# Gate-major GRUs, the edge GRU in one block with the score chain and the first row scores, and the node GRU in one block with the unit vectors

## The chip, the cores and the metric

The kernel runs on one core of a Trainium2 chip. A core has a matrix engine (TensorE, PE in the rows), VectorE (DVE), ScalarE (ACT), GpSimd (POOL) and SyncE (SP), which here only issues transfers. The time is the device time of one execution in microseconds (us), lower is better. A kernel is timed in several executions and the median counts.

## What is computed

Four graph layers on 4096 nodes with 128 channels, each followed by a residual sum and a layer norm. The change touches the second layer and the entry of the third; what they compute is this (the kernel's inputs `adj` and its transpose in blocks, `adjT`, hold 64 MB each):

```python
# second layer: dn = de = diag(adj); A = adj with a zero diagonal
ns = A @ x                                             # "node sums"
edge_output = gru_cell(ns, x, edge_Wih, edge_Whh, edge_bih, edge_bhh)
for each of 3 heads:                                   # "GAT"
    hW = h @ W
    hp, hm = (A > 0) @ hW, (A < 0) @ hW                # "mask sums"
    e = leaky_relu(concat(hp, hm) @ a)                 # score of every node
    att = softmax(where(A > 0, e[None, :], -9e15)) * A
    edge_support += att @ hW / 3
node_output = gru_cell(edge_support, x, node_Wih, ...)
x = layernorm(x + de[:, None] * edge_output + dn[:, None] * node_output)
# third layer
y = norm(x);  S = exp(8 * tanh(x @ x.T / (y @ y.T) * b / 8)) * adj
x = layernorm(x + (S / S.sum(-1)) @ x @ W.T + bias)

def gru_cell(x, h, Wih, Whh, bih, bhh):
    ir, iz, inn = split(x @ Wih.T + bih); hr, hz, hn = split(h @ Whh.T + bhh)
    r = sigmoid(ir + hr); z = sigmoid(iz + hz); n = tanh(inn + r * hn)
    return (1 - z) * n + z * h
```

## The kernel before

All data is float32 but for score pieces kept as sums of bfloat16 parts. Nodes are taken in 32 tiles of 128 (NT = 32), and for the GRUs in 8 groups of 4 tiles (512 columns). The program is a row of blocks; in a block each engine has its own list of instructions and the engines meet only at semaphores, and between blocks all engines wait for each other (a barrier). The stages, in order:

1. Layer 0 and the projections (up to about 390 us), untouched.
2. **Sums** (L775 and L782). For each tile, PE makes the node sums with fp32 products (L775) and then the mask sums from a bfloat16 mask that DVE writes (L761). 32 tiles.
3. **Score block.** A chain of small DVE operations (L819 to L865) turns the mask sums into scores, their bfloat16 parts and thresholds in `pcol`; PE transposes them (L876 to L889).
4. **Edge GRU block.** Nodes lie on partitions. SP loads weights and biases, then three broadcast rows `ebc` of 2 MB, then row 0 of `adj`. For each group PE transposes four tiles of source and hidden state (L518, L519), ACT copies them (L551, L552), PE makes the gates (L530 to L534), DVE adds the bias (L573) and mixes (L589 to L605), ACT has the tanh (L559, L562).
5. **GAT block.** POOL turns a row of `adj` (2 MB) into a mask in four pieces (L1223). DVE sets its diagonal (L1038) and makes three row scores per tile, one per head (L1049, one instruction over 4096 columns plus its maximum). ACT sums their exponentials (L1172). POOL splits the maxima (L1245, L1235, L1237), PE transposes them, and then per tile come 12 steps: PE exponents (L1122), ACT exp (L1196), DVE weighs with the adjacency block (L1067), PE weighted sum (L1132). DVE clears the block's diagonal (L109) once a tile. POOL also scales the denominators (L1252, `thrice`), from which DVE has the reciprocal (L1075), and adds the three heads (L1257, L1259). DVE makes the scores of tile t+2 while it weighs tile t, and POOL the mask of tile t+3. Rows 0 and 1 have to be scored before the first weighing, and row 2's mask right after the first one.
6. **Node GRU block** (L518 to L605 again, with other buffers), which loads support, x and edge output in 256 KB pieces; then bn_stats (L611) and the layer norm of all tiles at once.
7. **Unit vectors** and the cosine loop: normalise (L1630, L1677), transpose (L1559), x times W2 (L1570), and from L1578 on the cosine tiles: PE cosines, ACT tanh and exp, DVE weighs (L1738), PE weighted sum (L1589), DVE finishes the tile. The last layer (L1616) follows without a gap.

In each block the order on an engine is the order in which its code is written. `next_layer()` is a short step of all engines between layers.

## Time and profile before

| | us |
|---|---|
| median of the runs (2786.51 to 2788.43, 3 runs) | 2787.47 |
| the profiled execution, its own time | 2789.35 |
| its span, first to last instruction | 2787.6 |

| stage in the trace | from | to |
|---|---|---|
| sums | 391 | 651 |
| score block and edge GRU | 655 | 760 |
| GAT, up to the second weighing of tile 0 | 763 | 819 |
| GAT, the loop | 819 | 1726 |
| node GRU, layer norm, unit vectors, up to the first weighted sum of the cosine loop | 1735 | 1861 |
| cosine loop and last layer | 1861 | 2787 |

The profiled execution is 1.9 us above the median and its span 1.75 us below its own time. Over the whole span PE is busy 91%, DVE 59%, ACT 46% and POOL 26%. Such shares are means over stages with different limits, so each stage has to be read alone. A row of the trace gives a start, a duration, the engine, the line in the kernel, output <- input, and in brackets how long the engine was idle before it and what released it.

### The profile page before, as it was taken

The numbers are of one execution on the slowest core, as the hardware profiler recorded it, in microseconds if no ns is written. First come the engines' busy times: TensorE is split into PE (matmuls) and PEld (weight loads), VectorE is DVE, ScalarE is ACT, GpSimd is POOL, SyncE is SP. The second block draws the span as 40 slices with busy tenths as digits, with TensorE's granted clock in tenths as the row PEclk, the third lists the DMA queues.
The fourth block names the chain that finished last, engine by engine and source line by source line (L and its number), as shares of the span: only waits on it lengthen the run. The fifth ranks groups of instructions, "written<-read, shape, count | busy, mean of one in ns | idle before, by whom it ended". The sixth has DMA issues, their size and how long they took to land. (4 is left out here: it accounts for less than half of the span.)

```text
span 2787.6 us, 56918 instructions
## 1 busy us (share of the span) xinstructions
PE 2523.4 (91%) x23725; PEld 2474.9 (89%) x23725; DVE 1651.9 (59%) x2502; ACT 1294.4 (46%) x1426; POOL 735.1 (26%) x748
## 2 busy tenths in 40 slices
PE   4899899995629999999999997859999999999999
PEld 3889879995529999999999997759999999999999
DVE  5884323323869999999999994754444442001334
ACT  4763130001248888888888883255555551000000
POOL 2552000000086676767766650000000000000000
PEclk8999989997969999999999999879999999999999
DMA  9595457762233434343434330234334436787885
GB/s 374 226 338 212 154 202 268 255 257 81 98 138 145 163 136 169 123 182 123 179 126 156 150 123 25 82 153 147 131 145 150 151 139 228 297 293 292 303 307 190
DMA packets 54512, 516.57 MB, mean 185 GB/s; under 512 B 6497, under 2 KB 16257, under 8 KB 24193
## 3 DMA queue, kind: packets, MB, share of 16 engines
q1 hardware_dynamic: 49456, 512.81, 49.1%
q10 hardware_dynamic: 4944, 2.25, 0.3%
q8 instruction: 73, 1.20, 0.2%
q14 instruction: 39, 0.31, 0.0%
HBM read 506.50 MB, written 8.54 MB: 185 GB/s over the span
## 5 line engine op out<-in xcount | busy, mean ns | idle before, releaser
L1132 PE MATMUL banks<-hW,wgt 128*128 128x128 f32 x6144 | 770.8, 279 | 0.0
L1132 PEld LDWEIGHTS banks<-hW,wgt 128*128 128x128 f32 x6144 | 718.2, 192 | 0.0
L1223 POOL TENSOR_SCALAR row<-row 128x1024 f32<-128x1024 f32 x128 | 462.7, 3631 | 118.2 <-POOLq L919 106.7
L1067 DVE SCALAR_TENSOR_TENSOR wgt<-banks,at 128x1024 f32<-128x1024 f32 x384 | 451.8, 1213 | 29.1 <-ACT banks L1196 28.9
L1049 DVE CUSTOM_DVE_ANT_0 score<-row,ebc 128x4096 f32<-128x4096 f32 x96 | 425.0, 4430 | 6.7 <-ACT score L1172 6.7
L1196 ACT ACTIVATE banks<-banks 128x1024 f32<-128x1024 f32 x384 | 382.0, 1007 | 100.9 <-PE banks L1122 97.2
L1172 ACT ACTIVATE score<-score,stats 128x4096 f32<-128x4096 f32 x96 | 355.6, 3704 | 26.9 <-DVE stats L1049 26.9
L1738 DVE TENSOR_TENSOR wgt<-expd,blk 128x1024 f32<-128x1024 f32 x128 | 156.8, 1225 | 261.6 <-ACT expd L1655 235.8
L1122 PE MATMUL banks<-mrow,prow 128*128 128x128 bf16 x3072 | 236.4, 220 | 28.1 <-DVE wgt L1067 27.5
L1589 PE MATMUL banks<-xw_ones,wgt 128*128 128x129 f32 x2048 | 257.3, 278 | 3.6 <-DVE wgt L1738 3.6
L1578 PE MATMUL banks<-xhT 128*128 (+1 forms) x2048 | 249.2, 275 | 0.0
L1589 PEld LDWEIGHTS banks<-xw_ones,wgt 128*128 128x128 f32 x2048 | 238.3, 191 | 6.7 <-DVE wgt L1738 4.1
L1578 PEld LDWEIGHTS banks<-xhT 128*128 128x128 f32 x2048 | 238.5, 192 | 0.0
L1642 ACT ACTIVATE tnh<-banks,bscale 128x1024 f32<-128x1024 f32 x128 | 142.5, 1113 | 202.6 <-PE banks L1578 202.5
L1122 PEld LDWEIGHTS banks<-mrow,prow 128*128 128x128 bf16 x3072 | 201.3, 99 | 38.9 <-DVE wgt L1067 33.2
L1616 PE MATMUL banks<-xhT,blk 128*128 128x128 f32 x2048 | 228.9, 275 | 0.0
L1616 PE MATMUL banks<-x,blk 128*128 128x128 f32 x2048 | 228.9, 275 | 0.0
L1616 PEld LDWEIGHTS banks<-xhT,blk 128*128 128x128 f32 x2048 | 228.8, 192 | 0.0
L1616 PEld LDWEIGHTS banks<-x,blk 128*128 128x128 f32 x2048 | 228.8, 192 | 0.0
L775 PE MATMUL banks<-x,ebc 128*128 128x128 f32 x1536 | 179.1, 278 | 2.5 <-DVE ebc L109 1.9
L775 PEld LDWEIGHTS banks<-x,ebc 128*128 128x128 f32 x1536 | 175.0, 193 | 3.7 <-issue 3.7
L1754 DVE TENSOR_SCALAR xhT<-banks,coef 128x128 f32<-128x128 f32 x32 | 11.2, 351 | 213.2 <-PE banks L1616 213.2
(270 smaller groups left out, 2582.9 us busy)
## 6 DMA issues: line engine op xcount, KB each, us to landing
blk<-in_adjT_blk_dram SPq DMA_DIRECT2D x64, 2048.0 KB, 7.6
row<-in_adj_dram SPq DMA_DIRECT2D x32, 2048.0 KB, 9.3
at<-in_adjT_blk_dram SPq DMA_DIRECT2D x32, 2048.0 KB, 7.5
blk<-in_adj_cols_dram SPq DMA_DIRECT2D x32, 2048.0 KB, 7.5
ebc<-in_adjT_blk_dram SPq DMA_DIRECT2D x27, 2048.0 KB, 7.6
at_block<-in_adjT_blk_dram SPq DMA_DIRECT2D x18, 2048.0 KB, 7.7
ring_last<-in_adjT_blk_dram SPq DMA_DIRECT2D x8, 2048.0 KB, 7.6
row<-in_adjT_blk_dram SPq DMA_DIRECT2D x7, 2048.0 KB, 8.7
```

The lines of the kernel that those rows point to most:

```text
L775: last = nc.tensor.matmul(ps[:, u % 2, 0:D], ring[u][:, j * P:(j + 1) * P], x[:, j * P:(j + 1) * P], start=(j == 0), stop=(j == NT - 1))
L1049: nc.vector.tensor_tensor_reduce(score_of(u, h), row[:, u * N:(u + 1) * N], ebc[:, h * N:(h + 1) * N], BIG, BIG / 2, ALU.add, ALU.min, nma ...
L1067: nc.vector.scalar_tensor_tensor(out=wgt[q % WGT][:, :], in0=ps[:, 2 * (q % BANKS):2 * (q % BANKS) + 2, :] .rearrange("p a c -> p (a c)"), ...
L1122: last = nc.tensor.matmul(ps[:, 2 * (q % BANKS) + k // 4, (k % 4) * P:(k % 4 + 1) * P], prow[:, j * P:(j + 1) * P], mrow[u][:, h * P:(h + ...
L1132: last = nc.tensor.matmul(ps[:, 6 + u, h * D:(h + 1) * D], wgt[q % WGT][:, k * P:(k + 1) * P], hW[:, (j * HEADS + h) * D:(j * HEADS + h + ...
L1172: nc.scalar.activation(score_of(u, h), score_of(u, h), ACT.Exp, scale=-1.0, bias=nmax[u][:, h:h + 1], accum_out=den[u][:, h:h + 1]).then_i ...
L1196: nc.scalar.activation(at, at, ACT.Exp).then_inc(s_r, 1)
L1223: nc.gpsimd.tensor_scalar(piece, piece, 0.0, None, ALU.is_equal).then_inc(s_mask, 1)
L1578: last = nc.tensor.matmul(ps[:, 2 * (q % 2) + k // 4, (k % 4) * P:(k % 4 + 1) * P], xhT[:, j * P:(j + 1) * P], xhT[:, bass.ts(t, P)], star ...
L1589: last = nc.tensor.matmul(ps[:, 4 + u % 2, 0:XW], wgt[q % 2][:, k * P:(k + 1) * P], xw[:, j * XW:(j + 1) * XW], start=(j == 0), stop=(j == ...
L1616: last = nc.tensor.matmul(ps[:, 6 + u % 2, 0:D], blk[u][:, j * P:(j + 1) * P], operand[:, j * P:(j + 1) * P], start=(j == 0), stop=(j == N ...
L1738: nc.vector.tensor_tensor(wgt[q % 2][:, :], expd[q % 2][:, :], blk[u][:, q * CH:(q + 1) * CH], ALU.mult).then_inc(s_b, 1)
```

## The change

Five things change; the order of the arithmetic within a product stays.

**GRUs with gates on partitions.** A class `Gru` computes each gate transposed: the weights are the stationary side, 512 columns of nodes move. Per group there are 6 products of 512 columns, no transposes of source and hidden state for the edge GRU (x is stored transposed to `xT_spill` in the projections, the node sums are computed transposed as `nsT`), the bias goes in with the tanh on ACT, and DVE has 5 operations of 512 columns.

**Sums.** Per tile the mask sums now come ahead of the node sums. The last two node-sum products (`TAIL = 2`) move out of the loop.

**One block for score chain, edge GRU and first row scores.** It holds the two last node-sum products, the score chain (fewer, wider operations, three scalings moved to ACT), the edge GRU, POOL's masks of rows 0 and 1, and the six row scores of rows 0 and 1, one in each of the GRU's iterations 1 to 6.

**GAT.** On POOL, the adding of the heads and `thrice` each stand one mask later.

**Node GRU, layer norm, unit vectors and x times W2 in the cosine block.** They run as one pipeline over the 8 groups, with unit vectors three groups behind the gates (`LAG = 3`). The inverse roots are a chain on POOL. `next_layer()` stands ahead of it. The scaling of x times W2 is on ACT, and bias2 is added per tile in `finish`.

The core of the diff. The class `Gru`, gates on PE and candidate on DVE:

```diff
+            def gates(self, pe, q):
...
+                nc.tensor.matmul(ps[:, 0, :], w[:, 0:P], self.src(q), start=True, stop=False)
+                nc.tensor.matmul(ps[:, 0, :], v[:, 0:P], self.hid(q), start=False, stop=True).then_inc(self.s_r, 1)
...
+                nc.tensor.matmul(ps[:, 3, :], w[:, 2 * P:3 * P], self.src(q), start=True, stop=True).then_inc(self.s_i, 1)
...
+            def candidate(self, dve, q):
+
+                dve.wait_ge(self.s_tr, q + 1)
+                dve.wait_ge(self.s_hb, q + 1)
+                nc.vector.scalar_tensor_tensor(out=self.hb, in0=self.tr, scalar=1.0, in1=self.hb, op0=ALU.add,
+                                               op1=ALU.mult).then_inc(self.s_c, 1)
+                dve.wait_ge(self.s_c, 3 * q + 1)
+                dve.wait_ge(self.s_i, q + 1)
+                nc.vector.scalar_tensor_tensor(out=self.n, in0=self.hb, scalar=0.5, in1=ps[:, 3, :], op0=ALU.mult,
+                                               op1=ALU.add).then_inc(self.s_v, 1)
```

The end of the sums on PE, and DVE's iterations in the edge block:

```diff
+                            def ending(signed):
+                                for t in range(NT - RING, NT):
+                                    mask_sums(t, t % RING, NT // RING - 1, signed)
+                                    if NT - RING < t < NT - RING + 1 + RING - TAIL:
+                                        node_sums(t - 1, (t - 1) % RING)
...
+                            for q in range(GROUPS):
+                                dve.wait_ge(s_hid[q % 2], 16 * (q // 2 + 1))
+                                edge.candidate(dve, q)
+                                if 1 <= q <= len(EARLY):
+                                    t, h = EARLY[q - 1]
+                                    if h == 0:
+                                        row_diagonal(dve, t, t)
+                                    if t == 0:
+                                        dve.wait_ge(s_ebc[h], 16)
+                                        if h < SLOTS:
+                                            dve.wait_ge(s_ns, NT)
+                                    row_ready(dve, t, h)
+                                    row_scores(t, t, h)
+                                edge.mix(dve, q)
```

POOL's loop body in GAT:

```diff
-                                if not (isinstance(t, int) and t == 0):
-                                    add_heads(t - 1)
-                                for m in range(MASKS):
-                                    if left >= 3:
-                                        pool.wait_ge(s_nm, (t + 2) * HEADS + (m + 1) // 2)
-                                        row_mask(t + 3, 1 - u, m)
-                                    if left and m == 1:
-                                        thrice(t + 1, 1 - u)
...
+                            for m in range(MASKS):
+                                if m == 2 and t >= 1:
+                                    add_heads(t - 1)
+                                if left >= 3:
+                                    pool.wait_ge(s_nm, (t + 2) * HEADS + (m + 1) // 2)
+                                    row_mask(pool, t + 3, 1 - u, m)
+                                if left and m == 2:
+                                    thrice(pool, t + 1, 1 - u)
```

In the cosine block, PE's iterations, DVE's iterations and the added step of `finish`:

```diff
+                        for q in range(GROUPS):
+                            if q + 1 < GROUPS:
+                                turn_support(q + 1)
+                            if q >= LAG:
+                                turn_unit(q - LAG)
+                            pe.wait_ge(s_ete, q + 1)
+                            node.gates(pe, q)
+                            if q >= LAG:
+                                if q == LAG:
+                                    pe.wait_ge(s_w, 32)
+                                weight_unit(q - LAG)
+                            if q >= 1:
+                                turn_back(q - 1)
+                        turn_back(GROUPS - 1)
...
+                        for q in range(GROUPS):
+                            node.candidate(dve, q)
+                            if q >= 1:
+                                residual_in(q - 1)
+                            node.mix(dve, q)
+                            add_edge(q)
+                            if q >= 2:
+                                units(q - 2)
...
+                            nc.vector.tensor_tensor(xt, xt, b2b[:, :], ALU.add).then_inc(s_biased, 1)
+                            dve.wait_ge(s_biased, t + 1)
```

**Where the row scores of rows 0 and 1 stand on VectorE.** Before, they open the GAT block, behind a barrier; L1049 is one score, L1038 the diagonal of the mask:

```order
L1038 TENSOR_TENSOR row<-row,ident 128x128
L1049 ISA score,stats<-row,ebc 128x4096
L1049 ISA stats 128x1
L1049 ISA score,stats<-row,ebc 128x4096
L1049 ISA stats 128x1
L1049 ISA score,stats<-row,ebc 128x4096
L1049 ISA stats 128x1
```

After, they stand in the edge GRU's iterations (L544, L548 the candidate of a group; L554, L557, L560 its mix; L834 the diagonal; L843 a score):

```order
L544 SCALAR_TENSOR_TENSOR region<-region 128x512
L548 SCALAR_TENSOR_TENSOR region<-region,banks 128x512
L834 TENSOR_TENSOR row<-row,ident 128x128
L843 ISA region,stats<-row,ebc 128x4096
L843 ISA stats 128x1
L554 TENSOR_TENSOR region<-region 128x512
L557 SCALAR_TENSOR_TENSOR region<-region 128x512
L560 SCALAR_TENSOR_TENSOR region<-region 128x512
L544 SCALAR_TENSOR_TENSOR region<-region 128x512
L548 SCALAR_TENSOR_TENSOR region<-region,banks 128x512
L843 ISA region,stats<-row,ebc 128x4096
```

A score now stands between the candidate of a group and its mix.

**GpSimd in the GAT loop.** Before, one tile reads (L1245 to L1235 split the maxima, L1257 and L1259 add the heads, L1223 is a quarter of a mask, L1252 is `thrice`):

```order
L1235 CAST mcol<-stats 128x3
L1257 TENSOR_TENSOR es_sum<-es_sum,col 128x128
L1259 TENSOR_TENSOR es_sum<-es_sum,col 128x128
L1223 TENSOR_SCALAR row<-row 128x1024 x2
L1252 TENSOR_SCALAR stats<-stats 128x3
L1223 TENSOR_SCALAR row<-row 128x1024 x2
L1245 TENSOR_SCALAR mcol<-stats 128x36 x3
```

After, with L875 for the mask, L904 for `thrice`, L1273 and L1275 for the heads, L897 for the split:

```order
L887 CAST mcol<-stats 128x3
L875 TENSOR_SCALAR row<-row 128x1024 x2
L1273 TENSOR_TENSOR es_sum<-es_sum,col 128x128
L1275 TENSOR_TENSOR es_sum<-es_sum,col 128x128
L875 TENSOR_SCALAR row<-row 128x1024
L904 TENSOR_SCALAR stats<-stats 128x3
L875 TENSOR_SCALAR row<-row 128x1024
L897 TENSOR_SCALAR mcol<-stats 128x36 x3
```

Two quarters of the mask now stand ahead of the heads, and one more ahead of `thrice`.

**TensorE in the node GRU.** Before, the transposes and gates of the node block run without the unit vectors. After, an iteration from 3 on reads as follows (L1551 turns the support of the next group, L1568 the unit vectors of three groups before, L510 to L521 are the gates, L1578 is x times W2, L1559 turns the GRU's output back):

```order
L1551 MATMUL banks<-ident,blk_0 128x128 x4
L1568 MATMUL banks<-ident,node_xhat 128x128 x4
L510 MATMUL banks<-node_esT,node_wih 128x512
L511 MATMUL banks<-blk_1,node_whh 128x512
L514 MATMUL banks<-blk_1,node_whh 128x512
L517 MATMUL banks<-node_esT,node_wih 128x512
L518 MATMUL banks<-blk_1,node_whh 128x512
L521 MATMUL banks<-node_esT,node_wih 128x512
L1578 MATMUL banks<-w,xhT 128x128 x4
L1559 MATMUL banks<-ident,node_outT 128x128 x4
```

**VectorE in the node GRU.** Its iteration, after (L544, L548 candidate; L1775 to L1785 residual and statistics of the group before; L554 to L560 mix; L1766 edge output; L1796 unit vectors of two groups before):

```order
L544 SCALAR_TENSOR_TENSOR node_work<-node_work 128x512
L548 SCALAR_TENSOR_TENSOR node_work<-node_work,banks 128x512
L1775 SCALAR_TENSOR_TENSOR x<-banks,diag,x 128x128 x4
L1781 BN_STATS stats<-x 128x6 x4
L1785 BN_AGGR moments<-stats 128x2 x4
L554 TENSOR_TENSOR node_work<-blk_1,node_work 128x512
L557 SCALAR_TENSOR_TENSOR node_work<-node_work 128x512
L560 SCALAR_TENSOR_TENSOR node_outT<-node_work 128x512
L1766 TENSOR_TENSOR node_outT<-node_outT,blk_2 128x512
L1796 TENSOR_SCALAR node_xhat<-x,moments,node_roots 128x128 x4
```

The unit vectors end an iteration on VectorE, and the gates of the next one stand behind their transpose on TensorE.

## Rows read from the trace of the kernel before

**Rows 1.** Windows: length, busy PE, PEld, DVE, ACT, POOL, granted clock, DMA share, GB/s.

```profile
391.00:652.00 261.00, 259.79 (x3072) 258.77 (x3072) 79.46 (x63) 14.06 (x64) 0.00 (x0) 0.99 0.61 225
...
819.00:1726.00 907.00, 890.93 (x9285) 880.05 (x9285) 854.96 (x656) 740.03 (x687) 563.62 (x455) 1.00 0.36 137
...
1861.00:2325.00 464.00, 461.90 (x4053) 458.98 (x4054) 199.56 (x356) 259.29 (x253) 0.00 (x0) 1.00 0.39 142
```

**Rows 2.** The same view in short stretches: the granted clock about pauses of TensorE.

```profile
651.40:654.00 2.60, 0.00 (x0) 0.00 (x0) 0.00 (x0) 0.17 (x1) 0.00 (x0) 1.00 0.03 6
654.60:657.00 2.40, 0.00 (x0) 0.00 (x0) 1.62 (x5) 0.00 (x0) 1.10 (x36) 0.50 0.03 7
...
804.80:807.80 3.00, 2.69 (x24) 2.42 (x24) 0.00 (x0) 3.00 (x1) 3.00 (x2) 0.50 0.02 5
808.20:812.00 3.80, 0.00 (x0) 0.00 (x0) 3.58 (x1) 3.80 (x4) 3.80 (x2) 0.92 0.00 0
```

**Rows 3.** Timeline of VectorE: first and last step of the score chain.

```profile
655.24 0.36 DVE L819 TENSOR_TENSOR score_parts<-raw 128x192 f32<-128x192 f32 x1 [17.53 <-PEq L742]
...
672.60 0.15 DVE L865 COPY rem<-rem 128x1 f32<-128x1 f32 x1
```

**Rows 4.** Timeline of TensorE at the start of the edge GRU.

```profile
687.81 0.48 PE L518 MATMUL banks<-ident,ns 128*128 128x128 f32 x1 [8.05 <-DMA edge_braw<-in_edge_b_dram]
...
692.71 1.06 PE L530 MATMUL banks<-edge_wih,edge_srcT 128*128 128x256 f32 x2
693.56 1.06 PE L531 MATMUL banks<-edge_whh,edge_xT 128*128 128x256 f32 x2
```

**Rows 5.** Timeline of VectorE: the second weighing of tile 0.

```profile
819.13 3.46 DVE L1067 SCALAR_TENSOR_TENSOR wgt<-banks,at 128x1024 f32<-128x1024 f32 x3
```

**Rows 6.** Transfers: KB each and us to landing, around the head and over the page.

```profile
ebc<-e_spill SPq DMA_DIRECT2D x3, 2048.0 KB, 14.7
row<-in_adj_dram SPq DMA_DIRECT2D x32, 2048.0 KB, 9.3
```

**Rows 7.** Timeline of VectorE in the GAT loop.

```profile
1057.52 1.13 DVE L109 SCALAR_TENSOR_TENSOR at<-ident,at 128x128 f32 x1
...
1098.02 4.42 DVE L1049 CUSTOM_DVE_ANT_0 score<-row,ebc 128x4096 f32<-128x4096 f32 x1
...
1105.22 0.29 DVE L1038 TENSOR_TENSOR row<-row,ident 128x128 f32 x1 [1.64 <-POOL row L1223]
```

**Rows 8.** Waits from 900 to 1690: engine and line <- releaser, us, times, longest.

```profile
DVE row L1038 <- POOL row L1223: 21.2, 13, 1.6
```

**Rows 9.** Timeline of GpSimd in the GAT loop.

```profile
1063.07 3.42 POOL L1252 TENSOR_SCALAR stats<-stats 128x3 f32<-128x3 f32 x1
...
1086.56 9.53 POOL L1223 TENSOR_SCALAR row<-row 128x1024 f32<-128x1024 f32 x2
```

**Rows 10.** Timeline of VectorE in the node GRU.

```profile
1758.04 0.69 DVE L591 SCALAR_TENSOR_TENSOR node_cand<-node_cand,node_pre 128x512 f32<-128x512 f32 x1
...
1764.32 1.14 DVE L605 SCALAR_TENSOR_TENSOR x<-node_diff,diag,node_edge 128x128 f32<-128x128 f32 x4
1765.49 0.87 DVE L611 BATCH_NORM_STATS2 stats<-x 128x6 f32<-128x128 f32 x4
```

**Rows 11.** Groups by line and form: busy us, mean ns (VectorE's norm, GpSimd's root).

```profile
L134 DVE TENSOR_SCALAR x<-x,moments,rstd 128x128 f32<-128x128 f32 x16 | 4.2, 341 | 0.0
...
L126 DVE BATCH_NORM_AGGREGATE moments<-stats 128x2 f32<-128x6 f32 x32 | 2.2, 149 | 0.0
...
L291 POOL TENSOR_TENSOR root<-root 128x1 f32<-128x1 f32 x32 | 6.5, 203 | 2.7
```

**Rows 12.** Node block's first issue (SP's queue), its first TensorE instruction, the cosine loop's first weighted sum.

```profile
1734.83 0.34 SPq L1442 DMA_DIRECT2D node_wih<-in_node_WihT_dram  x1
...
1743.91 0.45 PE L518 MATMUL banks<-ident,node_support 128*128 128x128 f32 x1 [17.96 <-DMA node_edge<-edge_spill]
...
1861.22 2.05 PE L1589 MATMUL banks<-xw_ones,wgt 128*128 128x129 f32 x16 [1.70 <-DVE wgt L1738]
```

1312 lines of the change are left out of this document (691 added, 621 removed).

## The prediction, made before the changed kernel ran

> **What bounds the kernel now.** I read the windows by stage first [rows 1]. In the sums PE is busy 259.79 of 261 us, in the cosine loop 461.90 of 464, at the full clock in both: these stages move only with PE's work. In the GAT loop PE is busy 890.93 of 907 and DVE 854.96, both nearly full, so there the waits decide. Only two stretches have slack to win: from the end of the sums (651.4) to the second weighing at 819.13 [rows 5], 168 us, and from the node block's first issue (1734.83) to the cosine loop's first weighted sum (1861.22), 126.4 us [rows 12]. Both are chains in which engines take turns.
>
> **The head: sums to second weighing, walked through.** (1) PE now needs a mask before its first product. DVE spends 79.46 us there on 63 operations, 32 of them masks [rows 1], some 2.3 each: the start slips 2.3. (2) The sums cost 259.79/32 = 8.12 a tile, of which about 0.97 are mask products, so a node product is 7.15; two leave the loop, -14.3. The loop ends at 651.4 + 2.3 - 14.3 = 639.4. (3) The next block's first DVE step came 3.8 us after PE's end (655.24) [rows 3]: now 643.0. (4) The two node products stand in that block. After a pause of 3.2 us or less the clock is at half speed [rows 2], and PE, started at 687.81, still spaced equal 256-column pairs by 0.85 at 693.56 [rows 4]; losing half speed for about 4.5 us costs 2.2. The first product ends at 652.5, then three transposes, then the second at 660.6; the small product that DVE's chain waits for stands behind it: 661. (5) Of DVE's chain of 17.5 us [rows 3] the thresholds of three heads, a scaling each moved to ACT, are left: 667.1; ACT's last scaling, a table load and the first tanh give 670.8, the first group's candidate and mix 675.2; the copies of the turned scores 4 us more, and iteration 1 starts at 678.5. So before the edge iterations begin, the clock stands 9 us ahead of 687.81 [rows 4].
>
> (6) An iteration of the edge GRU. DVE: candidate and mix, 5 operations at 0.72, 3.6; PE per group: 6 fp32 products of 512 columns; 256 columns took 0.85 at the half clock [rows 4], so 512 take 0.85 at the full one, 5.2 a group, 10.3 at the half clock. With a row score of 4.42 [rows 7] in between and 0.7 of handovers an iteration is 8.8; PE's 5.2 hide under it. Six of them, two diagonals and two stalls of the kind that L109 shows (1.13 instead of the 0.28 that the same form has elsewhere) [rows 7]: 56. The last group 4.4: 738.9, and the row sum's end and PE's turn of the maxima 741.6. If PE stays at half speed, its 10.3 become the period: 1.5 more a time, 9; if a broadcast (14.7 each [rows 6], three queued behind the score transfers) comes late for the first score, up to 8 more. (7) Barrier: 743.5. Row 2 is asked for only there, behind an adjacency block; a row takes 9.3 [rows 6], here 10: 753.5 (bounds 751 to 757). Four quarter masks, 11.1: half of the 5.5 that two cost when nothing disturbs them (9.53 for two with a score op beside them [rows 9]). DVE's diagonal of row 2 stands right behind the first weighing, so the second is at 765 against 819.13: **-54**. Price of the unknowns: -60 (warm, broadcasts early) to -38.
>
> What was before in the place of this gain: six scores at the GAT block's start, with masks ahead and PE idle; they cost 27 us of DVE that the GRU now overlaps with PE.
>
> **The GAT loop.** DVE's work per tile stays: 12 weighings, 3 scores, 2 diagonals. What changes is POOL's order. A diagonal wait of 1.64 in one tile of two (13 times, 21.2 us in 790) [rows 7, 8] goes, since three quarters of the mask stand earlier. But three new things appear. The quarter ahead of the heads begins while the diagonal op L109 is due (at 10.1 into the tile, quarter at 9.7): 0.45, between 0 and the 0.85 that L109 lost at 1057.52 [rows 7]. `thrice` took 3.42 when it began inside a score and 0.26 otherwise [rows 9], and it now stands one mask later, at 3.9 after the second score's end where DVE wants its reciprocal at 3.4: 0.65 of stall. Sum per tile: -0.82 + 0.45 + 0.65 is +0.3, while L109's loss of 0.85 in the other tile goes, -0.43 a tile. By the walk the period of 28.4 becomes 28.1: over 29 tiles **-7**. Ends: all waits gone, -18 (0.62 a tile); a stall of 0.85 everywhere and none gone, +8.
>
> What the rows show, that a POOL instruction begun inside a two-input DVE instruction ends with it [rows 9], is stated by the Trainium skill, "SBUF — State Buffer", section "SBUF: two separate sides", as an exclusive lock on a shared port pair, held for the whole instruction. The DVE op that began beside a mask lost 0.85 and not the mask's 2.77 [rows 7], which differs. By the lock taken literally each such meeting would cost up to 2.5 a tile, and the loop would be some 50 us longer. This is the slower rival below.
>
> **Node GRU to cosine loop.** `next_layer` moves, about 1 us back. The transfers ahead of the first gates: before, PE began 9.1 after the first issue [rows 12]; with one more piece per group and a transpose and copy, first gates at +12. Iterations 0 to 2 are without unit vectors: they end at +39.2. From 3 on the order closes a ring. DVE ends iteration q-1 with `units`; PE waits for it ahead of the gates of q; DVE's residual waits for PE's turn-back, which stands behind those gates. So PE and DVE add. PE: 4 transposes 0.45, gates 5.2, x times W2 0.45, turn-back 0.45 plus 0.3 of handover. DVE: residual 1.14 and statistics 0.87 [rows 10], aggregates 4 x 0.149, mix 3 x 0.72 and edge 0.72 from L591's 0.69 plus issue [rows 10], unit vectors 4 x 0.341 [rows 11]: 6.9. Together 13.7 warm, and with PE's 6.6 doubled 20.4. Which clock? In the ring PE rests some 7 us in each trip. After a pause of that length the clock is at half speed: it was full up to 654.0 and half from 654.6 after PE stopped at 651.4 [rows 2]. It was granted again 3.3 us (804.80 to 808.20 [rows 2]) to over 5.8 us (687.81 to 693.56 [rows 4]) after a restart. Half speed for the first 3.3 to 7.5 us of a trip's PE work costs 1.65 to 3.7: 15.4 to 17.4, taken 16.2. Five iterations, 3 to 7: 81, so +120.3. Then the tail, which the ring doesn't hide: the last residual (2.6), POOL's roots, 15 chained operations at 0.203 and issue 0.07 [rows 11], 4.1 for each of groups 6 and 7, unit vectors, turn, weights, scale, first cosines, tanh, exp, weighing: 22.7. First weighted sum at +143 against +126.4: +16.6. `next_layer` +1, colder first cosines +1.5: **+19**. Ends: warm ring and no cold cosines, +7 (13.7 x 5); half speed throughout and POOL's normalising of x in DVE's way, +45.
>
> A sentence of the Trainium skill ("TensorE: Matmul & The Clock Gate", section "HAM oscillation — how this bites in real kernels") says that a loop whose PE work is cut by idle gaps falls back to the low clock on every trip. No loop of this trace does that. By it the whole ring would run at 20.4 or between that and 17.4, which is rival C.
>
> **The rest.** The added bias in `finish` is one DVE operation of 0.3 per tile; DVE is busy 199.56 of 464 in that stage [rows 1] and behind PE: 0. In the last tile the chain has 1.5 us to spare before PE needs it.
>
> **Sum.** -54 - 7 + 19 = -42. The profile's own 2789.35 becomes 2747.3; the median lies 1.9 below the profiled run: 2745.5, given as 2746.
>
> **Rivals.** (B) *The ring stays warm.* If the half clock lasts 3.3 us or the engines meet less, entry +7, loop -10, head -56: -59, 2728. For it: 804.80 to 808.20 [rows 2]; against it: the pause of 7 us per trip. (C) *Cold everywhere.* Ring at 20.4 (+21 on the forecast's entry), edge iterations at PE's 10.3 (+9 on the head, of which some is hidden): -42 + 24 = -18, 2768. For it: PE works only 5.2 of 8.8 us in edge iterations; against it: pauses there are 3.6, about the length at which the clock fell. (D) *Slower.* A quarter mask or `thrice` begins just ahead of a DVE operation with two inputs in every tile of the GAT loop and blocks it to its end, at POOL's new places. It decides from 1.45 us more a tile: 29 x 1.45 = 42. At 1.7 a tile the loop gives +49 instead of -7: 2746 + 56 = 2802. For it: L109 and `thrice` above [rows 7, 9]; against: losses to DVE were 0.85 at most. (E) *The overlap doesn't happen.* Broadcasts and row masks late, so that DVE's scores wait inside the edge iterations and the GRU behind them: the head gains only what the chain shortened, 22 or so: 2778. For it: three broadcasts of 14.7 [rows 6] and 8 masks on POOL; against: by the walk some 22 us lie between the broadcasts' issue (657) and the first score (680).
>
> **How the numbers follow.** Forecast (2732 to 2760) 0.53, B 0.20, C 0.16, E 0.06, D 0.05. The range reaches down to B's middle less its loop bound, 2720, and up over C to 2774; E and D and a tail of B are left out, some 0.15 to 0.2. A measurement of this kernel can tell 0.2%, 5.6 us, from no change. Faster by more than that: the forecast, B, C and nearly all of E, 0.93; within it, 0.02 of E and D's near side: 0.03; slower 0.04.
>
> **What would show it.** After: the sums' last mask product near 640; the second product's end near 661; six scores between 680 and 735 at 8.8 apart (PE's clock full there); the second weighing of tile 0 at 765; in the GAT loop a pair of tiles in 56.2, no wait of the diagonal for POOL, a reciprocal that waits 0.6; in the node GRU trips of 16 us with the clock falling in each; the first weighted sum 143 after the first issue. The prediction is wrong if scores wait for broadcasts, if POOL's masks block DVE in the loop, or if the ring's trips are under 14 or over 19 us.

## The result, and the profile after

| | before | after |
|---|---|---|
| median of the runs (4 each) | 2787.95 | 2751.43 |
| lowest to highest | 2786.51 to 2791.73 | 2750.60 to 2753.26 |
| span of the profiled execution | 2787.6 | 2749.2 |

The ratio is 0.9868, with a 95% interval of 0.9856 to 0.9880: 36.5 us less. The prediction said 2746, within 2720 to 2774. The time is inside, 5.4 us above the point. Span against span it is -38.4 against the -42 of the sum.

The stages of the new trace, from the windows view (length, busy PE, PEld, DVE, ACT, POOL, granted clock, DMA share, GB/s):

```profile
391.00:640.00 249.00, 244.13 (x2944) 243.72 (x2944) 82.49 (x64) 13.75 (x63) 0.00 (x0) 0.99 0.64 236
640.00:742.00 102.00, 71.49 (x264) 41.09 (x264) 68.74 (x86) 51.91 (x55) 31.92 (x57) 0.86 0.44 158
742.00:769.00 27.00, 7.29 (x48) 6.74 (x48) 1.81 (x3) 4.99 (x7) 11.31 (x5) 0.56 0.71 282
769.00:1676.00 907.00, 888.55 (x9261) 877.07 (x9261) 857.88 (x658) 740.67 (x687) 515.78 (x459) 1.00 0.37 137
1676.00:1820.00 144.00, 86.23 (x293) 52.26 (x294) 60.82 (x185) 40.15 (x83) 57.32 (x168) 0.74 0.33 121
```

The long stages are as full of PE as in [rows 1]. What is new is the third row: 27 us in which PE is busy 7 and DVE 2.

The head on VectorE, from its timeline: first row score, end of the edge GRU, first and second weighing.

```profile
681.18 4.42 DVE L843 CUSTOM_DVE_ANT_0 region<-row,ebc 128x4096 f32<-128x4096 f32 x1 [0.19 <-DVE row L834]
...
740.57 0.69 DVE L560 SCALAR_TENSOR_TENSOR region<-region 128x512 f32<-128x512 f32 x1
...
747.22 1.23 DVE L1162 SCALAR_TENSOR_TENSOR region<-banks,region 128x1024 f32<-128x1024 f32 x1 [2.00 <-ACT banks L1254]
768.70 0.38 DVE L834 TENSOR_TENSOR row<-row,ident 128x128 f32<-128x128 f32 x1 [20.26 <-POOL row L875]
769.00 0.16 DVE L1170 RECIPROCAL stats<-stats 128x3 f32<-128x3 f32 x1
769.09 3.45 DVE L1162 SCALAR_TENSOR_TENSOR region<-banks,region 128x1024 f32<-128x1024 f32 x3
```

769.09 stands against 819.13 in [rows 5]: 50.0 less. No score stands between the two blocks any more, but DVE waits 20.26 for the mask of row 2. POOL's timeline shows why:

```profile
757.69 10.98 POOL L875 TENSOR_SCALAR row<-row 128x1024 f32<-128x1024 f32 x4 [42.77 <-DMA row<-in_adj_dram]
```

The node GRU on TensorE: the transpose of the unit vectors (the unit turn), which opens each of the five trips; three of them are shown, and the first products of a trip and its last one.

```profile
1718.13 1.12 PE L1568 MATMUL banks<-ident,node_xhat 128*128 128x128 f32 x4 [6.65 <-DVE node_xhat L1796]
1719.04 1.92 PE L510 MATMUL banks<-node_esT,node_wih 128*128 128x512 f32 x2
...
1725.28 1.02 PE L521 MATMUL banks<-node_esT,node_wih 128*128 128x512 f32 x2
...
1733.95 1.11 PE L1568 MATMUL banks<-ident,node_xhat 128*128 128x128 f32 x4 [5.89 <-DVE node_xhat L1796]
...
1781.50 1.11 PE L1568 MATMUL banks<-ident,node_xhat 128*128 128x128 f32 x4 [6.32 <-DVE node_xhat L1796]
...
1823.15 2.05 PE L1614 MATMUL banks<-xw_ones,wgt 128*128 128x129 f32 x16 [1.66 <-DVE wgt L1859]
```

Each trip begins with a wait of about 6 us for DVE's unit vectors, and 15.1 to 16.4 us lie between two (the unit turns that are left out stand at 1750.39 and 1765.45). The products at its start take twice what they take at its end (1.92 and 1.02): the clock falls in every trip. The block's first transfer was issued at 1679.91, so the first weighted sum came 143.2 after it, against 126.4 in [rows 12].

The accounts of the two spans:

| stretch | before | after | change |
|---|---|---|---|
| start to second weighing | 819.13 | 769.09 | -50.0 |
| second weighing to the node block's first issue | 915.70 | 910.82 | -4.9 |
| first issue to first weighted sum | 126.39 | 143.24 | +16.9 |
| first weighted sum to the end | 926.4 | 926.1 | -0.3 |

### The profile page after: what moved, and what is told of

Its sections match the earlier page's. It is cut to its first block and busy times, and to the rows that moved or that the text cites. A ratio compares the mean times of both kernels' runs of the same rounds, so it can differ in the third digit from the quotient of the medians.

```text
span 2749.2 us, 56120 instructions
## 1 busy us (share of the span) xinstructions
PE 2533.4 (92%) x23341; PEld 2434.8 (89%) x23341; DVE 1609.7 (59%) x2395; ACT 1296.4 (47%) x1429; POOL 730.5 (27%) x920
## 5 line engine op out<-in xcount | busy, mean ns | idle before, releaser
L1215 PE MATMUL banks<-hW,region 128*128 128x128 f32 x6144 | 771.7, 279 | 0.0
L1215 PEld LDWEIGHTS banks<-hW,region 128*128 128x128 f32 x6144 | 719.2, 193 | 0.0
L1162 DVE SCALAR_TENSOR_TENSOR region<-banks,region 128x1024 f32<-128x1024 f32 x384 | 452.1, 1215 | 25.9 <-ACT banks L1254 23.5
L875 POOL TENSOR_SCALAR row<-row 128x1024 f32<-128x1024 f32 x128 | 358.9, 2813 | 271.9 <-DMA row<-in_adj_dram 266.5
L843 DVE CUSTOM_DVE_ANT_0 region<-row,ebc 128x4096 f32<-128x4096 f32 x96 | 424.2, 4419 | 0.2 <-DVE row L834 0.2
L853 ACT ACTIVATE region<-region,stats 128x4096 f32<-128x4096 f32 x96 | 355.5, 3703 | 0.0
L691 PE MATMUL banks<-ebc,region 128*128 128x128 f32 x1536 | 181.1, 280 | 3.6 <-PEq L695 3.6
L691 PEld LDWEIGHTS banks<-ebc,region 128*128 128x128 f32 x1536 | 177.1, 195 | 3.6 <-issue 3.6
L1877 DVE TENSOR_SCALAR xhT<-banks,coef 128x128 f32<-128x128 f32 x32 | 11.2, 351 | 212.8 <-PE banks L1646 212.8
## 6 DMA issues: line engine op xcount, KB each, us to landing
hW<-in_adjT_blk_dram SPq DMA_DIRECT2D x3, 2048.0 KB, 13.7
ebc<-e_spill SPq DMA_DIRECT2D x3, 2048.0 KB, 12.5
```

The lines of the kernel that those rows point to most:

```text
L691: last = nc.tensor.matmul(ps[:, bank, 0:P], x[:, j * P:(j + 1) * P], ring[u][:, j * P:(j + 1) * P], start=(j == 0), stop=(j == NT - 1))
L843: nc.vector.tensor_tensor_reduce(score_of(u, h)[:, :], row[:, u * N:(u + 1) * N], ebc[:, h * N:(h + 1) * N], BIG, BIG / 2, ALU.add, ALU.mi ...
L853: nc.scalar.activation(score_of(u, h)[:, :], score_of(u, h)[:, :], ACT.Exp, scale=-1.0, bias=nmax[u][:, h:h + 1], accum_out=den[u][:, h:h ...
L875: nc.gpsimd.tensor_scalar(piece, piece, 0.0, None, ALU.is_equal).then_inc(s_mask, 1)
L1162: nc.vector.scalar_tensor_tensor(out=wgt[q % WGT][:, :], in0=ps[:, 2 * (q % BANKS):2 * (q % BANKS) + 2, :] .rearrange("p a c -> p (a c)"), ...
L1215: last = nc.tensor.matmul(ps[:, 6 + u, h * D:(h + 1) * D], wgt[q % WGT][:, k * P:(k + 1) * P], hW[:, (j * HEADS + h) * D:(j * HEADS + h + ...
```

## Experiments

Each run stands beside runs of the kernel before on the same chip, whose median was 2791.4, 2791.2, 2787.1 or 2786.8, so small differences are read from ratios (this kernel over the one before) and from stretches of the traces. "The changed kernel" is the one of the prediction. "Entry" is the stretch from the node block's first issue to the first weighted sum, 143.2 there. A ring is a circle of waits: each engine waits for a step of the other, so that one trip around it costs the sum of the steps. "Hidden pieces" are the 256 KB loads of the hidden state, one per group.

### The node ring: order and clock

First the order on PE:

```diff
                             if q + 1 < GROUPS:
                                 turn_support(q + 1)
-                            if q >= LAG:
-                                turn_unit(q - LAG)
                             pe.wait_ge(s_ete, q + 1)
                             node.gates(pe, q)
                             if q >= LAG:
+                                turn_unit(q - LAG)
```

> The changed kernel, with one edit in the node GRU: on PE the turn of the unit vectors (three groups back) stands behind the gates of the group, not ahead of them. Theory 1, the closed ring (PE's gates of q wait for the last DVE step of q-1, DVE's residual waits for PE's turn-back behind those gates): a trip falls from 15 to 16.4 us to about 9.5, DVE's 6.9 and 1.5 plus 1 of waiting, and the five trips give back 30: 2721. Rival 2, DVE's residual still waits for the turn-back behind gates, unit turn and weights, so that PE and DVE stay serial: a trip of 14 or more, 2742 or above.

Measured: 2732.82, ratio 0.9793 (0.9774 to 0.9812). The entry took 119.2 (first issue 1685.70, first weighted sum 1804.89): -24. The trips are 10.5 to 11.3. So the ring between DVE's last step and PE's gates is real and cost five times 5; but the trip stopped at 10.9, not at the 9.5 of the expectation. DVE now waited elsewhere:

```profile
1737.63 1.13 DVE L1774 SCALAR_TENSOR_TENSOR x<-banks,diag,x 128x128 f32<-128x128 f32 x4 [1.70 <-PE banks L1559]
...
1744.34 1.12 DVE L1795 TENSOR_SCALAR node_xhat<-x,moments,node_roots 128x128 f32<-128x128 f32 x4 [1.51 <-POOL node_roots L1673]
```

Then the clock alone, with the order as it was:

```diff
                             if q >= LAG:
+                                if q > LAG:
+                                    pe.wait_ge(s_ev, q - LAG)
+                                for _ in range(8):
+                                    nc.tensor.matmul(ps[:, 6, 0:384], ident[:, :], wih[:, :], start=True, stop=True)
                                 turn_unit(q - LAG)
```

> The changed kernel, with eight 384-column fp32 products of no use (5.1 us at the full clock) on PE in each trip of the node ring, in the 5.9 to 6.7 us in which PE waits for the unit vectors. The output is the same. If the half clock at the start of each trip costs what the prediction says (15.8 against 13.7 a trip), trips fall to 13.7 to 14 and the kernel gains 8 to 11: 2741. If the clock costs nothing there, or the filler is itself at half speed and lasts 10 us, trips stay at 15.8 or grow to 18: 2751 to 2765.

Measured: 2746.36, ratio 0.9846 (0.9830 to 0.9862); entry 132.1, -11. Unit turns at 1737.81 and 1751.27, a trip of 13.46. The clock over the trips, of the changed kernel and of this one:

```profile
1718.00:1781.00 63.00, 39.39 (x124) 21.95 (x124) 29.39 (x88) 18.59 (x39) 28.04 (x84) 0.77 0.09 34
```

```profile
1724.00:1778.00 54.00, 50.51 (x188) 29.16 (x188) 29.92 (x90) 18.60 (x39) 28.16 (x84) 1.00 0.11 39
```

At a granted clock of 1.00 the trip is 13.46, at 0.77 it is 15.8. Useless work made the kernel faster: the half speed cost 2.4 a trip, 11 in all. The serial order costs what lies between 13.46 and the 10.9 of the run before.

Next, the turn-back ahead of the unit turn as well:

```diff
                             node.gates(pe, q)
+                            if q >= 1:
+                                turn_back(q - 1)
                             if q >= LAG:
+                                turn_unit(q - LAG)
                                 if q == LAG:
                                     pe.wait_ge(s_w, 32)
                                 weight_unit(q - LAG)
-                            if q >= 1:
-                                turn_back(q - 1)
```

> The changed kernel with, on PE in each node GRU trip, the order gates, turn-back of the group before, unit turn, unit weights (in the first experiment the unit turn and weights stood ahead of the turn-back, and DVE waited 1.7 to 3.3 for the turn-back in trips of 10.9). Theory 1: the turn-back's input is long ready, DVE no longer waits for it, and the trip is DVE's own work, 1.44 + 6.9 + 0.5, or the POOL chain's 7 to 8: about 9, 10 us less over five trips than the first experiment: 2724 beside 2754 for the changed kernel. Rival 2: PE's own 6.6 plus its wait for the unit vectors, which are DVE's last step of a trip, and the copy on ACT make the trip: 10.9 again, 2733. Rival 3: POOL's roots (DVE waited 1.5 for them in one trip) become the bound: 10, 2729.

Measured: 2726.84, ratio 0.9785 (0.9769 to 0.9801), entry 118.6. DVE no longer waits for the turn-back, and yet its unit vectors come 10.76 apart, each time: what the third line of the expectation said, with another size. (PE's unit turns stand 10.1 to 11.4 apart, the same in the mean.) The two engines in one trip:

```profile
1727.67 1.12 DVE L1795 TENSOR_SCALAR node_xhat<-x,moments,node_roots 128x128 f32<-128x128 f32 x4 [3.21 <-POOL node_roots L1673]
...
1738.44 1.11 DVE L1795 TENSOR_SCALAR node_xhat<-x,moments,node_roots 128x128 f32<-128x128 f32 x4 [3.21 <-POOL node_roots L1673]
```

```profile
1728.90 3.51 POOL L1681 TENSOR_SCALAR x<-x,moments,node_roots 128x128 f32<-128x128 f32 x4 [0.70 <-DVE node_xhat L1795]
1732.49 0.64 POOL L1663 TENSOR_SCALAR node_roots<-moments 128x4 f32<-128x4 f32 x1
...
1738.20 0.20 POOL L1673 TENSOR_TENSOR node_roots<-node_roots 128x8 f32<-128x8 f32 x1
```

POOL waits for the unit vectors, normalises x for 3.51, makes the next roots for 5.9, and DVE waits for these: a second ring, hidden under the first. It is tested at the end.

### The GAT loop

```diff
+                            if t >= 1:
+                                add_heads(t - 1)
                             for m in range(MASKS):
-                                if m == 2 and t >= 1:
-                                    add_heads(t - 1)
                                 if left >= 3:
                                     pool.wait_ge(s_nm, (t + 2) * HEADS + (m + 1) // 2)
                                     row_mask(pool, t + 3, 1 - u, m)
-                                if left and m == 2:
+                                if left and m == 1:
                                     thrice(pool, t + 1, 1 - u)
```

> The changed kernel with POOL's order in the GAT loop put back: heads added ahead of the mask, thrice after the second quarter. Theory 1: the order is what shortened the loop by 5.3 us (906.97 to 901.65), so with the old one the diagonal's 1.64 in every second tile is back: 2757. Rival 2: the steady period is 28.4 in both traces, the 5.3 come from the loop's ends, and the order changes nothing: 2751. Rival 3: with rows now arriving as they do, the old order is better, since the reciprocal no longer waits 0.55 a tile: 2740.

Measured: 2755.61, ratio 0.9875 (0.9859 to 0.9892); the loop, from second weighing to first issue, took 914.7. The unedited kernel was then run again, since two kernels with the new order (the two node ring edits above) had loops of 914.4 and 915.6.

> The changed kernel once more, unedited, beside the next three, since two profiles with the same GAT loop (the two runs with an edit in the node GRU) took 914 and 915.5 us from the second weighing to the node block's first issue where the first profile of the changed kernel took 910.8. If the loop's length scatters between executions by that much, this one lies anywhere from 910 to 916 and the 5 us that the loop seemed to gain are no effect of the new order; 2751 to 2756. If 910.8 is what the new order gives, it comes back at 911 and 2751.

Measured: 2754.52, ratio 0.9873 (0.9857 to 0.9889), a loop of 915.2. So the same program gave 910.8 and 915.2, and the old order 914.7 and 915.7 (the kernel before). The nine traces with the new order in the loop (these four, the one of the turn-back above and those of the edits of the head below) lie between 909.4 and 915.7, 913.3 in the mean, against 915.2 in the mean of the two with the old order. The gain of 4.9 in the first pair of traces is no more than this scatter. Why the order gives next to nothing is in the waits. Old order, and new order in the repeated run, 800 to 1640 us:

```profile
DVE row L834 <- POOL row L875: 22.8, 14, 1.6
```

```profile
DVE stats L1170 <- POOL stats L904: 15.6, 28, 0.6
```

Fourteen waits of 1.6 for the mask went and 28 of 0.55 for `thrice` came: 7 us less. Where these 7 went is not shown: the weighings waited 8.6 in place of 5.5 for ACT in this pair, but 3.2 to 15.0 in the other traces of the new order. Putting `thrice` ahead of the third quarter should then keep both gains:

```diff
                                 if m == 2 and t >= 1:
                                     add_heads(t - 1)
+                                if left and m == 2:
+                                    thrice(pool, t + 1, 1 - u)
                                 if left >= 3:
                                     pool.wait_ge(s_nm, (t + 2) * HEADS + (m + 1) // 2)
                                     row_mask(pool, t + 3, 1 - u, m)
-                                if left and m == 2:
-                                    thrice(pool, t + 1, 1 - u)
```

> The changed kernel with thrice ahead of the third quarter mask on POOL, everything else as it is. Theory 1: DVE's reciprocal waits 0.55 in 28 tiles because thrice stands behind a 2.77 mask that begins at the score's end; with thrice first it is there 2.8 earlier, nothing else moves, -15: 2736. Rival 2: DVE is not the bound by that much, PE or ACT take over and half of it stays: 2744. Rival 3: thrice falls into a score and the masks slip behind it, the diagonal of the row waits instead: 2751.

Measured: 2740.19, ratio 0.9819 (0.9800 to 0.9838), a loop of 900.4, 14.8 less than in the repeated run. Theory 1, in size too. `thrice` runs at 1039.77 for 0.26 and the reciprocal at 1042.16 waits for nothing, where in the changed kernel they stood at 1044.51 and 1044.80. "Nothing else moves" did not hold: from 800 to 1640 us a row score took 4.56 in the mean, 4.44 in the repeated run, and PE waited 2.0 in place of 14.1 for the weighings. The changed kernel:

```profile
1044.80 0.17 DVE L1170 RECIPROCAL stats<-stats 128x3 f32<-128x3 f32 x1 [0.55 <-POOL stats L904]
```

### The head

Row 2 and 3 asked for inside the edge block:

```diff
                                 if q + 2 < GROUPS:
                                     hidden(q + 2)
+                                if q == 3:
+                                    sp.wait_ge(s_nm, HEADS)
+                                    sp.dma_start(row[:, 0:N], adj[2 * P:3 * P, :]).then_inc(s_row[0], 16)
+                                if q == 6:
+                                    sp.wait_ge(s_nm, 2 * HEADS)
+                                    sp.dma_start(row[:, N:2 * N], adj[3 * P:4 * P, :]).then_inc(s_row[1], 16)
...
                             thrice(pool, 0, 0)
+                            for m in range(MASKS):
+                                row_mask(pool, 2, 0, m)
```

> The changed kernel, with row 2 asked for behind group 3's store and row 3 behind group 6's, inside the edge block, and the mask of row 2 made there by POOL. Theory 1: DVE's 20.3 us before the diagonal of row 2 (748.4 to 768.7) is all wait for that transfer and mask; it goes, the second weighing comes at about 749, and the kernel gains 19 to 20: 2732. Rival 2: the two 2 MB transfers delay the 256 KB pieces of the hidden state that PE waits for (17.7 us in 6 waits now), edge iterations grow from 9.3 to 11 each, and half the gain is lost: 2742. Rival 3: PE, at half speed after the block, or masks of row 2 beside the scores of row 1 take all of it: 2750.

Measured: 2736.21, ratio 0.9803 (0.9787 to 0.9819). The second weighing came at 754.80, 13.9 ahead of the repeated run's 768.72. The 20 us of waiting is gone; the first weighing came 6.9 later (753.30 against 746.41), 1.1 of it because the sums ended later. Of the rest rival 2 has a part: PE waited 20.2 in place of 18.0 for the hidden pieces, 6.04 of it for one piece, and started the next products at half speed. Rival 3 may have another, since row 2's mask took POOL 14.0 beside the scores; no run parts the two.

```profile
734.69 2.07 PE L510 MATMUL banks<-region 128*128 128x512 f32 x2 [6.04 <-DMA region<-xT_spill]
```

The scores behind the GRU in place of inside it:

```diff
                                 edge.candidate(dve, q)
-                                if 1 <= q <= len(EARLY):
-                                    t, h = EARLY[q - 1]
...
-                                    row_scores(t, t, h)
                                 edge.mix(dve, q)
+                            for t, h in EARLY:
...
+                                row_scores(t, t, h)
```

> The changed kernel with the six first row scores (and their sums on ACT) behind the edge GRU's last group, in the same block, in place of one in each iteration. Theory 1: the overlap is worth what the scores cost on DVE less what their iterations would take without them: an iteration alone would be bound by PE's 5.2 to 7 and the handovers, about 7.5 against 9.6 now, so six trips give back 13 and the scores (4.42 x 6 plus two waits for a sum, 4 each) cost 33: the overlap is worth 20, 2771. Rival 2: iterations without scores are DVE and ACT chains of 5, then the overlap is worth only 8: 2759. Rival 3: it hides all 27: 2778.

Measured: 2762.18, ratio 0.9904 (0.9880 to 0.9928): 7.7 slower than the repeated run. Without scores seven trips of the edge GRU take 50 us (679.19 to 729.15), 7 each, since PE waits for hidden pieces (6.85, 2.29 and 2.12) and starts again at half speed; then come 27 us of scores. The first weighing is 16.9 later (763.28), the second only 11.2 (779.93), as the adjacency block ahead of row 2 in the queue went out during the scores. So putting the scores into the GRU is worth 17 at the first weighing and 11 of the head's 50 at the second; the medians differ by 8, rival 2's figure, because loop and entry were 1.4 and 1.0 shorter in this trace. The rest of the 50 must come from what was idle or serial before (blocks with barriers, masks ahead of scores, the score chain); no run parts it.

One node-sum product in the score block in place of two:

```diff
-                    TAIL = 2
+                    TAIL = 1
```

> The changed kernel with one node-sum product moved into the score block in place of two (TAIL = 1). Theory 1: DVE's score chain waits 4.75 us and then 6.02 for PE behind the two products, so a product there hides no more than the chain's own length; the first product's half-speed start costs 2.7, and with one product back in the loop the chain ends within 1 us of where it does now: 2751. Rival 2: the prediction's reading, each product moved is 7.15 off the path: with one back, 2758.

Measured: 2765.41, ratio 0.9913 (0.9896 to 0.9929): 11 slower, which neither side foresaw; 9.3 of it stand at the second weighing. The loop of sums ended at 648.4 in place of 638.8 (it also began 1.7 later). The score chain, as theory 1 says, did not suffer: the first candidate stands at 672.46, and at 672.82 in the repeated run. What suffered is one iteration on: PE's second row of products waited for its hidden piece,

```profile
691.55 2.07 PE L510 MATMUL banks<-region 128*128 128x512 f32 x2 [12.91 <-DMA region<-xT_spill]
```

where in the repeated run it waited 4.22. Behind the first product stand the turned score rows, which SP writes and sends back as three broadcasts; these went out at 663.58 in place of 656.96, and the three broadcasts, row 1 and half a block, 9 MB, were issued ahead of the piece. DMA was at its full share meanwhile (0.99 from 665 to 685). The test of that:

```diff
-                            sp.dma_start(row[:, N:2 * N], adj[P:2 * P, :]).then_inc(s_row[1], 16)
-                            sp.dma_start(blk[0][:, 0:HALF], adjT[0][:, 0:HALF]).then_inc(s_at[0], 16)
...
                                     hidden(q + 2)
+                                if q == 0:
+                                    sp.dma_start(row[:, N:2 * N], adj[P:2 * P, :]).then_inc(s_row[1], 16)
+                                if q == 1:
+                                    sp.dma_start(blk[0][:, 0:HALF], adjT[0][:, 0:HALF]).then_inc(s_at[0], 16)
```

> One node-sum product in the score block (TAIL = 1), and row 1 and the first half of the first adjacency block asked for behind the hidden pieces of groups 2 and 3. Theory 1, what one product less in the tail cost (11 us) is the transfer queue: the score rows are turned 6.7 us later, broadcasts, row 1 and half a block (9 MB) end later, and PE waits 12.9 us for a 256 KB piece behind them. With 3 MB fewer ahead of that piece the wait falls to 5 or less, and the time to 2757 to 2759. Rival 2, it is DVE's chain that is later: 2765 stays.

Measured: 2750.60, ratio 0.9868 (0.9851 to 0.9884). Against the 0.9913 of the run before this is 12.5 us less, where the expectation had 6 to 8, but little of it comes from the move. PE's wait for the piece fell from 12.91 to 9.32, not to 5 or less. The first two candidates on DVE and the one behind that piece:

```profile
667.35 0.94 DVE L544 SCALAR_TENSOR_TENSOR region<-region 128x512 f32<-128x512 f32 x1 [3.90 <-ACT region L532]
...
674.70 0.69 DVE L544 SCALAR_TENSOR_TENSOR region<-region 128x512 f32<-128x512 f32 x1 [2.23 <-ACT region L532]
...
689.05 0.69 DVE L544 SCALAR_TENSOR_TENSOR region<-region 128x512 f32<-128x512 f32 x1 [6.07 <-ACT region L532]
```

The first candidate came 5.1 earlier than with one product alone and the transfers as they were (672.46). The move can't have done that: PE's first gates already stood 4.3 earlier (656.53 against 660.79), ahead of the place where either moved transfer was issued before (664.91). The loop of sums ended 2.5 earlier, and the product behind it took 7.4 in place of 9.0. Another 6.3 is the GAT loop, 909.4 against 915.7, scatter again. From the first candidate to the first weighing this run took 80.7, the one before it 82.5 and the repeated run 73.6. So the two moved transfers account for about 2 of the 9 us. That PE waits for a transfer there is shown by the rows; that it waits behind the queue, most likely behind the three broadcasts that stayed ahead, is argued from the order of the issues and the DMA share, and no run shows it.

### Together

The edits that gained (turn-back and then unit turn behind the gates, `thrice` ahead of the third quarter, row 2 and 3 early), and with them row 1 and half a block behind the hidden pieces:

> All in one: gates ahead of turn-back, unit turn and weights in the node ring; thrice ahead of the third quarter mask; row 2 and 3 asked for in the edge block and row 2's mask made there; and row 1 and the first half of the first adjacency block asked for behind the hidden pieces of groups 2 and 3. If the parts add, from 2754: -30 (ring), -14 (thrice), -18 (row 2), -4 (hidden pieces no longer behind 3 MB): 2688. If the gain of an early row 2 and the thrice order overlap or transfers collide, 2700 or more.

Measured: 2702.75, ratio 0.9693 (0.9677 to 0.9709). Stretch by stretch the parts add: entry 118.5, GAT loop 902.4, second weighing at 754.38, against 142.4, 915.2 and 768.72 in the repeated run, together 51. The 2688 of the expectation missed by 15 because its parts were too large: 30 for the ring (24), 18 for row 2 (14 at the second weighing) and 4 for row 1 and half a block behind the hidden pieces, which gave nothing that can be seen here. Then POOL's ring:

```diff
-                            pool.wait_ge(s_xh, q + 1)
-                            for k in range(4):
...
-                            last.then_inc(s_x2, 1)
+                            if q >= 1:
+                                normalise(q - 1)
+                        normalise(GROUPS - 1)
```

> The combined kernel (2703) with one more edit: in the node GRU, POOL makes the inverse roots of a group before it normalises x of the group before. In the run with the turn-back first every trip was 10.76, and POOL's own chain is exactly that: 0.70 after DVE's unit vectors, 3.51 to normalise x, 0.09, 5.7 for the roots and their issue, then 0.7 to 1 of unit vectors again; DVE waited 3.21 for the roots in every trip. Theory 1, this ring sets the trip: with the roots first they run beside DVE's mix, the wait of 3.21 goes, the trip becomes DVE's own 7.6 to 8.2, 5 trips give 13 and the tail 3 to 6 more: 2686. Rival 2: PE at half speed and its own order (gates 5.2 to 7.5, turn-back, wait for unit vectors, ACT's copy, weights) hold the trip near 10: 2699. Rival 3: normalising x on POOL beside DVE's two-input steps delays DVE instead: 2703 or more.

Measured: 2690.06, ratio 0.9650 (0.9634 to 0.9666). Entry 107.8, 10.6 less. Two trips are 8.3 to 8.4 (unit turns at 1693.74, 1702.15, 1710.45), later ones 8.6 to 10.1, with DVE waiting 1.8 to 2.4 for roots again: POOL's own work, roots and 3.4 to 4.0 of normalising, is then the trip. This version is 61 us faster than the changed kernel and 97 faster than the one before.

## Why the prediction was right, and where it was off

**Head, -54 predicted, -50.0.** The walk held nearly mark by mark. Loop of sums: end 639.4 predicted, 639.06 (the start slipped 3.95, not 2.3; the loop itself was 1.9 shorter). First product's end 652.5 and 652.3, second 660.6 and 659.9, thresholds 667.1 and 667.6, iteration 1 at 678.5 and 678.6. The six iterations were given 56 and took 57.4, with 9.0 to 10.8 in each: the longest, the first, had two steps of DVE stretched to 1.5 from 0.69 while POOL made a mask, as allowed for, and the second and sixth waited 1.2 to 1.3 for products that had come late and at half speed. The half speed is the unknown that the prediction named; that it comes from waiting for hidden pieces, 17.7 us in six waits, it did not see. The last group was to end at 738.9 and ended at 741.3. What missed is step 7: row 2 was to land at 753.5 and landed at 757.7, a bit beyond its bound of 757. It was asked for 1.3 later (744.83) and took 12.9 in place of 10, with a 2 MB block issued ahead of it; in the run with the scores behind the GRU, where that block had gone out before, it took 7.6. Masks 11.0 against 11.1. That is 4 of the 5 us by which the point missed. The prediction saw that row 2's diagonal stands behind the first weighing; it didn't see it as 20 us to be had.

What was wrong in this part is the reading of why. It said that six scores cost 27 us of DVE "that the GRU now overlaps". The overlap is worth 11 at the second weighing. The two products in the tail the walk had right on DVE's chain, and not at 7.15 each, as the expectation of the run with one product puts it: it took 14.3 out of the loop and put both products back, with DVE waiting for the second at 661, and by the same steps one product in the tail ends the chain at about the same time (672.46 and 672.82 for the first candidate). What it left out is what the earlier turned rows release: with one product in the tail the transfers start later, PE waits 12.91 for a hidden piece, and the second weighing comes 9 later. Two products in the tail are right, for a reason that the sum didn't contain.

**GAT loop, -7 predicted, -4.9 in the first traces, -0.5 in the repeated run.** In the mean of nine traces it is -1.9 against the two with the old order. The step that failed is the balance of the three new things. The period from tile to tile (21 tiles from about 850 to 1450 us) was 28.44 before, 28.33 after and 28.44 in the repeated run, not 28.1. The wait of 1.64 went as said (no wait of L834 in the new trace against 14). The reciprocal's wait was put at 0.65 and measured 0.55 in 28 tiles, as said. The terms as written, -0.82, +0.45, +0.65 and -0.43, add up to -0.15 a tile and -4.4 in all; the -7 rests on -0.24. Either is as small as the scatter of the loop between executions. L109 (now L110) has a mean of 0.71 with the old order and 0.56 to 0.78 in the traces with the new one, about where the terms put it (0.73), since a quarter mask still begins as it starts.

The rule quoted there (the Trainium skill, "SBUF — State Buffer", "SBUF: two separate sides", an exclusive lock for the whole instruction) did not decide it. The new order lets `add_heads` begin inside a score (1036.43, 4.41 long), and it ends 0.3 behind the score's end, which is the rule's behaviour:

```profile
1037.42 3.73 POOL L1273 TENSOR_TENSOR es_sum<-es_sum,col 128x128 f32<-128x128 f32 x1
```

A POOL operation of 0.45 became 3.73, and DVE lost nothing. The other way round the rule is not what the trace shows: a mask of 2.77 begun at 1031.93, just ahead of L110 (1032.27), cost it 0.6 and not the 2.4 that were left of the mask. Rival D, 1.7 a tile, is excluded by every trace of the new order.

**Entry, +19 predicted, +16.9.** First gates +12 predicted and 11.5 (1691.41), iteration 2's end 39.2 and 38.2, five trips 81 and 78.2, tail 22.7 and 26.9: together 143 and 143.2. The ring, its order and its price were right, and the filler run showed the clock's share, 2.4 a trip of the 2.5 that the prediction had allowed, with 13.46 warm against its 13.7. The errors in trips and tail cancel, which is luck: the tail was short by 4 since POOL's roots wait there behind normalising (DVE idle 4.94 and 7.57 for them). What the prediction did not name is the second ring on POOL, which binds once the first is open. `next_layer` and colder first cosines were put at +2.5. The first lies ahead of the first issue and not in this stretch (from the last store of support to the first issue it is 7.16, before 6.88); the first cosines did run slower (3.38 for 16 in place of 1.84), but from the first tanh to the first weighted sum it is 4.95, before 5.17.

Every trip began at the half clock, as the Trainium skill ("TensorE: Matmul & The Clock Gate", "HAM oscillation — how this bites in real kernels") says of a loop cut by idle gaps. But its products were back at full speed 3 to 6 us into the trip (in the first trip 1.92 and 1.91 for the first two pairs, 1.02 from the fourth; in the last 1.91 and then 1.16), so the trips stood at 15.1 to 16.4 and not at the 20.4 of half speed throughout; the rows decide, and the prediction took the value between.

**The rest.** The added bias in `finish` is an operation of 0.29 on DVE and cost nothing, as said: from the first weighted sum to the end it is 926.1, before 926.4.

**Rivals.** B (a warm ring) is excluded by the 0.77 of granted clock, and the filler run shows what it would have given: 11. C needs 20.4 a trip and 10.3 an edge iteration. The first is not there. Of the second there is a part: the scores stand 9.7 apart in the mean, not the 8.8 of the sum, at a granted clock of 0.86 in that stage. E, scores waiting for broadcasts: the first score waited 0.19 for its row only. Late transfers did cost time elsewhere, in PE's waits for hidden pieces.

Open: what sets the scatter of the GAT loop between 909 and 916 us; what the hidden piece waits behind when one product stands in the tail; and how the 39 us of the head's gain that are not the overlap divide between wider GRU operations, the barriers that are gone and the shorter score chain.

## What to carry to other kernels

When a pipeline is put together across engines, write down for each engine which step of the neighbour it waits for and close the circle: the trip is the sum of what stands on it, and one step moved behind the gates gave 24 us. After opening one ring look for the next one at once; here it was on POOL, 10.76 us around, the same to the hundredth in each trip. And look at what else stands behind a moved step: one product more ahead of the turned rows left the arithmetic where it was and delayed the second weighing by 9 us. When a test of one cause comes out well, read where in the trace the time was gained: here most of 12 us lay where the edit could not reach.

## What the runs showed of the hardware

Products of no use on a waiting TensorE paid for themselves: 5.3 us of them per trip raised the granted clock from 0.77 to 1.00 and shortened the trip from 15.8 to 13.5. A small GpSimd operation of 0.45 begun inside a row score of VectorE lasted 3.73, while the score kept its 4.41; the other way round a VectorE operation of 0.28 begun just behind the start of a 2.77 mask on GpSimd lasted 0.85. The same program's loop of 32 tiles took 910.8 and 915.2 us in two profiled executions at the same granted clock of 1.00, so a single pair of traces does not resolve 5 us there.
